# Context attention of the second layer: minima stored query by query, and four places in the order of the work

## The edit

The minima tensor in DRAM is laid out query by query (128 runs of 4 numbers) and no longer head by head, and `shift` with it; the copy into `spread` reads `shift` with a stride. In the first step of a unit, ScalarE issues the read-back after the value copy and no longer before it. In the second step it copies the row into `spread` after the key copy and no longer before it. In the third step TensorE makes the sums of the weights after the key tile and no longer before it.

```diff
@@ -1393,8 +1393,8 @@
         ones = s.sb("ones", [P, P])
         picked = weights_t[:, SLOTS - 2:].rearrange("p s r k q -> p (s r k q)").rearrange("p (b k d) -> p b k d", k=2, d=D)
         highest, folded_max = s.sb("highest", [P, HG, HALF]), s.sb("folded_max", [P, HG, P])
-        minima_dram = nc.dram_tensor("context_minima", (NU, HG, P), F32, kind="Internal").ap()
-        shift = s.sb("shift", [P, HG, P])
+        minima_dram = nc.dram_tensor("context_minima", (NU, P, HG), F32, kind="Internal").ap()
+        shift = s.sb("shift", [P, P, HG])
         partial = s.sb("partial", [P, 2, HG, P])
         inverse, quotient = s.sb("inverse", [P, P]), s.sb("quotient", [P, P])
         queries_t = s.sb("queries_t", [P, 2, NG, P])
@@ -1453,8 +1453,8 @@
         def pe_step(n):
             u, c = divmod(n, NCH)
             b, g = divmod(u, NG)
-            out = [("score_t", u, c)] * (u < NU) + [("sums", u - 2)] * (c == 2 and u >= 2 and u - 2 not in TALLIED)
-            out += [("key", u + 1, c)] * (u + 1 < NU) + value_tiles(n) + [("turned", u)] * (c == NCH - 1 and u < NU)
+            out = [("score_t", u, c)] * (u < NU) + [("key", u + 1, c)] * (u + 1 < NU)
+            out += [("sums", u - 2)] * (c == 2 and u >= 2 and u - 2 not in TALLIED) + value_tiles(n) + [("turned", u)] * (c == NCH - 1 and u < NU)
             out += [("attend", (n - LAG) // NCH, (n - LAG) % NCH)] * (0 <= n - LAG < NU * NCH)
             out += [("hidden", b + 1)] * (g == 2 and c == 1 and b + 1 < B) + [("query", b + 1)] * (g == 2 and c == 2 and b + 1 < B)
             return out + [("output", b - 1)] * (1 <= b < B - 1 and g == 1 and c == 3) + [("output", B - 2)] * (n == NU * NCH + 1)
@@ -1463,10 +1463,10 @@
             u, c = divmod(n, NCH)
             exps = [("exp", *divmod(n - NCH - 1, NCH), r) for r in range(HG)] * (0 <= n - NCH - 1 < NU * NCH)
             minima = [(what, u - 1) for what in ("minima_out", "minima_in")] * (c == 0 and 1 <= u <= NU)
-            out = [("copy", u, c, r) for r in range(HG)] * (u < NU) + minima[:1] + [("spread", u - 1)] * (c == 1 and 1 <= u <= NU)
+            out = [("copy", u, c, r) for r in range(HG)] * (u < NU) + minima[:1]
             values = value_tiles(n)
-            out += [("key", u + 1, c)] * (u + 1 < NU) + values[:len(values) - 1]
-            return out + exps[:2] + minima[1:] + values[-1:] + exps[2:]
+            out += [("key", u + 1, c)] * (u + 1 < NU) + [("spread", u - 1)] * (c == 1 and 1 <= u <= NU) + values[:len(values) - 1]
+            return out + exps[:2] + values[-1:] + minima[1:] + exps[2:]
 
         def dve_step(n):
             u, c = divmod(n, NCH)
@@ -1582,20 +1582,20 @@
                         if u:
 
                             act.wait_ge(shifted, u * NCH * HG)
-                        nc.scalar.copy(spread[:], shift[:]).then_inc(shift_spread, 1)
+                        nc.scalar.copy(spread[:], shift[:].rearrange("p q r -> p r q")).then_inc(shift_spread, 1)
                     elif what == "exp":
                         n, r = u * NCH + t[2], t[3]
                         act.wait_ge(shifted, n * HG + r + 1)
                         nc.scalar.activation(weights_t[:, n % SLOTS, r], weights_t[:, n % SLOTS, r], ACT.Exp).then_inc(exped, 1)
                     elif what == "minima_out":
                         act.wait_ge(minima_set, u + 1)
-                        act.dma_start(minima_dram[u].rearrange("r q -> q r"), row_min[:], allow_slow_non_contiguous=True).then_inc(minima_landed, 16)
+                        act.dma_start(minima_dram[u], row_min[:]).then_inc(minima_landed, 16)
                     elif what == "minima_in":
                         act.wait_ge(minima_landed, 16 * (u + 1))
                         if u:
                             act.wait_ge(shift_spread, u)
-                        act.dma_start(shift[:].rearrange("p r q -> p (r q)"),
-                                      broadcast(minima_dram[u].rearrange("r q -> (r q)"))).then_inc(shift_landed, 16)
+                        act.dma_start(shift[:].rearrange("p q r -> p (q r)"),
+                                      broadcast(minima_dram[u].rearrange("q r -> (q r)"))).then_inc(shift_landed, 16)
                     elif what == "key":
                         b, g = divmod(u, NG)
                         act.wait_ge(loaded, 16 * LOADS)
```

## What the kernel has to compute

```python
q = query @ Wq.T + bq
k = key @ Wk.T + bk
v = value @ Wv.T + bv
...
scores = jnp.einsum('bhtd,bhsd->bhts', q, k) * scale
attn = jax.nn.softmax(scores, axis=-1)
ctx = jnp.einsum('bhts,bhsd->bhtd', attn, v)
...
return ctx @ Wo.T + bo
```

## Baseline

| | |
|---|---|
| time, median of 3 (lowest to highest) | 3909.53 us (3907.73 to 3918.95) |
| span of the profiled execution | 3921.2 us |
| mean granted TensorE clock | 0.986 |
| busy TensorE (PE) | 3746.8 us, 96% |
| busy VectorE (DVE) | 2212.4 us, 56% |
| busy ScalarE (ACT) | 1525.4 us, 39% |
| busy GpSimd (POOL) | 1012.3 us, 26% |
| first and last write of the minima | 2455.2 and 3603.7 us |

### Profiler output for the unedited kernel

The page is one execution under the profiler, slowest core; times in us unless marked ns, Lnnn a source line. Parts: engine busy times, 40 slices in busy tenths (PEclk is TensorE's granted clock), DMA queues, the critical chain, the costliest instruction groups (busy, mean ns, idle before and its releaser), DMA issues. The chain is left out here.

```text
span 3921.2 us, 73601 instructions
## 1 busy us (share of the span) xinstructions
PE 3746.8 (96%) x29918; PEld 2714.0 (69%) x29918; DVE 2212.4 (56%) x4864; ACT 1525.4 (39%) x3725; POOL 1012.3 (26%) x857
## 2 busy tenths in 40 slices
PE   8999999999999999999999999999999999999897
PEld 4777777777777777867756556666666666667785
DVE  4555555555555545535555413676676766766557
ACT  3233222232323323224433222555555555565444
POOL 2020201011010202002221021354554554553222
PEclk9999999999999999999999999999999999999999
DMA  4112222212121212120040574212212212101100
GB/s 151 61 59 65 65 65 65 65 55 72 48 65 44 80 42 85 54 71 23 24 134 28 169 263 127 63 20 66 65 24 66 63 26 64 52 20 31 37 2 23
DMA packets 159837, 254.81 MB, mean 65 GB/s; under 512 B 28112, under 2 KB 66640, under 8 KB 157712
## 3 DMA queue, kind: packets, MB, share of 16 engines
q1 hardware_dynamic: 121872, 188.15, 15.2%
q0 software_dynamic: 13104, 47.98, 3.7%
q10 hardware_dynamic: 24528, 13.96, 1.7%
HBM read 216.97 MB, written 33.10 MB: 64 GB/s over the span
## 5 line engine op out<-in xcount | busy, mean ns | idle before, releaser
L581 PE MATMUL swishmax_attended<-swishmax_weights_t,swishmax_context 128*128 128x128 f32 x4096 | 520.1, 275 | 3.4 <-DVE swishmax_values_t L505 3.4
L1561 POOL TENSOR_TENSOR context_partial<-context_partial,context_weights_t 128x512 f32<-128x512 f32 x300 | 382.4, 1275 | 466.4 <-ACT context_weights_t L1589 449.9
L435 ACT ACTIVATE swishmax_xes<-swishmax_score,swishmax_neg_max 128x512 f32<-128x512 f32 x256 | 177.1, 694 | 806.9 <-DVE swishmax_neg_max L470 806.9
L581 PEld LDWEIGHTS swishmax_attended<-swishmax_weights_t,swishmax_context 128*128 128x128 f32 x4096 | 487.9, 192 | 3.8 <-issue 3.8
L1770 PE MATMUL context_bank<-ahead_stream,ahead_staged 128*128 128x512 f32 x1024 | 485.3, 617 | 3.1 <-PEq L1138 1.7
L595 PE MATMUL swishmax_bank<-ahead_stream,ahead_w 128*128 128x512 f32 x1024 | 464.2, 596 | 7.4 <-DMA ahead_stream<-in_context_t_dram 7.4
L581 PE MATMUL swishmax_attended<-swishmax_weights_t,swishmax_sides 128*128 128x128 f32 x3072 | 384.9, 275 | 0.0
L581 PEld LDWEIGHTS swishmax_attended<-swishmax_weights_t,swishmax_sides 128*128 128x128 f32 x3072 | 363.6, 192 | 0.0
L1770 PEld LDWEIGHTS context_bank<-ahead_stream,ahead_staged 128*128 128x128 f32 x1024 | 189.0, 195 | 213.4 <-issue 199.0
L1779 PEld LDWEIGHTS context_bank<-ahead_w,ahead_stream 128*128 128x128 f32 x2304 | 276.9, 192 | 80.6 <-issue 55.3
L1670 DVE TENSOR_TENSOR context_weights_t<-context_weights_t,context_spread 128x512 f32<-128x512 f32 x512 | 314.7, 679 | 30.1 <-ACT context_spread L1585 25.9
(11 more groups left out here) (379 smaller groups left out, 5787.3 us busy)
## 6 DMA issues: line engine op xcount, KB each, us to landing
ahead_stream<-in_context_t_dram SPq DMA_DIRECT2D x78, 1024.0 KB, 6.1
swishmax_context<-in_context_dram POOLq DMA_DIRECT2D x32, 1024.0 KB, 5.7
swishmax_down<-_L_xattn_value_down_dram SPq DMA_DIRECT2D x64, 256.0 KB, 4.3
swishmax_up<-in_L_xattn_value_up_dram SPq DMA_DIRECT2D x32, 512.0 KB, 5.9
ahead_values<-ahead_staged SPq DMA_DIRECT2D x14, 1024.0 KB, 8.8
context_values<-ahead_values SPq DMA_DIRECT2D x56, 256.0 KB, 3.2
experts_w<-in_L_ffn_W_dram SPq DMA_DIRECT2D x16, 512.0 KB, 12.4
context_shift<-context_minima ACTq DMA_DIRECT2D x32, 256.0 KB, 4.8
```

The costliest lines, as they stand in the source:

```text
L435: nc.scalar.activation(xes[:, n % XES, r, :], score[r][:], ACT.Exp, bias=neg_max[:, e, r, c:c + 1]).then_inc(exped, 1)
L581: last = nc.tensor.matmul(product(i)[:, m, :], side(left, c, k, m), weights_t[:, n % 2, right, k, :], start=c == 0 and k == 0 and m == 0 a ...
L1561: link(nc.gpsimd.tensor_tensor(acc, acc, w_t[:, :, k, :], ALU.add))
```

## Forecast, written ahead of the run

The prediction took TensorE to set the pace in the second layer's context attention, delayed by a chain starting on ScalarE. 72 us won less 30 us given back made 42 us net, so 3867 us, between 3828 and 3904 us.

## Timing with the edit

Change in run time: -2.3%.

The changed kernel takes 3821.47 us (median; 3819.55 to 3829.65) against 3912.91 us of the kernel before, a ratio of 0.977 with a 95% interval of 0.976 to 0.979.

A forecast was written before the change was run, and what follows sets the result against it.

The forecast's parts named there:

- 72 us won: Second layer's context attention: hidden transposes' wait, most of the score tiles' waits and slow key tiles removed, together about 72 us.
- 30 us given back: Fourth chunk's score tile: sums behind the key tile delay the third chunk's maxima, about 1 us in each of 31 units.
- a shorter write: Minima write to DRAM: 128 runs of four numbers land several microseconds sooner than the 10 us of 512 single numbers.
- the wait of the hidden transposes for key copies: TensorE, transposes of the hidden rows: they no longer wait 24.8 us for key copies.
- the score tiles' waits for maxima: TensorE, score tiles: most of their 21.9 us of waits for maxima goes.
- slow key tiles: TensorE, key tile behind the late score tile: about 20 units lose 1.2 us each (4.92 less 3.70), 25 us.
- the value copy ahead of the wait: ScalarE's queue: value copy placed before the wait for the minima write, counted toward the gain, no size of its own.
- the key copy ahead of the broadcast's wait: ScalarE's queue: key copy placed before the wait for the broadcast row, counted toward the gain, no size of its own.
- The feared loss: Fourth score tile waits 3.7 us more in all 31 units, 115 us against 72, kernel 3952 us; slower: chance 0.07.
- The strided row copy: ScalarE's copy of the row now reads with a stride; counted as nothing.

## Afterwards

### Why the prediction was right in direction and wrong in size

The prediction was 3867 us, a gain of 42 us made of 72 us won and 30 us given back. Measured were 91 us between the medians (3912.91 and 3821.47), and 95.3 us in the stage between the first and the last write of the minima.

**The main cause.** The minima of each unit go to DRAM as 128 runs of four numbers and no longer as 512 single numbers. The write now lands 1.4 us after its issue, where ScalarE had been released about 10 us after it (issued at 2718.04, released at about 2728.6, in one unit). Ahead of its value copies alone that had held ScalarE for 104.5 us, in 22 of 32 units. With the new layout alone, every order as before, the kernel took 3790.37 us, a ratio of 0.965 to the 3922.61 us of the kernel before in the same set of runs, and the stage fell from 1148.5 to 1020.3 us. This step, a shorter write that lets the score copies and maxima come in time, was right. The read-back's median landing also fell, from 4.8 to 3.3 us in that kernel; its share was not measured by itself.

**The failed step: the gain of 72 us was mis-sized; it measured 128.2 us.** (Between the medians it is 132.2 us; the stage before was traced once, and its executions differ by up to 27 us.) The prediction added the wait of the hidden transposes for key copies (24.8 us), most of the score tiles' waits for maxima (21.9 us), and 25 us for slow key tiles. TensorE's rows in the stage, before against the new layout alone, give:

| part | us won |
|---|---|
| score tiles, wait | 29.0 - 3.9 = 25.1 |
| score tiles, busy | 185.1 - 146.4 = 38.7 |
| hidden transposes, wait and busy | 24.8 + 1.6 = 26.4 |
| key tiles, busy | 455.9 - 445.3 = 10.6 |
| sums, wait and busy | 11.1 + 1.5 = 12.6 |
| value tiles, wait and busy | 9.6 + 2.6 = 12.2 |

These make 125.6 us of the 128.2. The largest part was left out: a score tile that starts as the maxima come in, head after head, takes about 2.05 us and not 1.17 us, so its cost is not only the 0.7 to 0.9 us of wait in front of it. That stretch is not the clock: in the changed kernel 22 score tiles waited, and each took about 2.06 us at a granted clock of 1.00. The waits of the sums and of the value tiles were left out too.

The slow key tile was priced too high: the 4.92 us of one unit were taken for 20 units, and all key tiles of the stage together won 10.6 us. The prediction put the slow tile down to late maxima; the rows show a lower clock. In the kernel before, the granted clock fell to 0.50, the lower level of 1.2 GHz, from 2735.7 to 2739.0 us, after TensorE had waited 0.93 us and within a wait of 0.48 us, and was back at 1.00 (2.4 GHz) from 2739.0 us. So 2.49 us of that tile ran at half speed, which by estimate is the 1.2 us it was slow. Over the stage the clock rose from 0.98 to 1.00. By estimate 0.02 of 1148.5 us is 23 us for all tiles together, near the 25 us that were put on the key tiles, which is chance.

**The moves.** The prediction counted the value copy ahead of the wait and the key copy ahead of the broadcast's wait among what brings the gain. They bring none: with the three moves and the old write, the kernel was slower, at 1.004 of before. ScalarE's wait for the write only moved, from the value copy to the exponentials (146.4 us, 31 times). TensorE idled 5.5 us less in the stage and was busy 24.6 us longer, at a granted clock of 0.96 in place of 0.98.

**What is given back.** About 30 us were expected, 1 us in each unit, from the sums behind the key tile. Measured: 32.9 us, the stage with the whole change (1053.2 us) less that with the layout alone. The place was right, the fourth score tile behind the third chunk's maxima; that the size agrees is in part luck. In 22 units, not 31, that tile waits about 0.7 us and then takes 2.06 us, which makes 34.9 us over the layout alone (14.8 of wait, and 166.5 less 146.4 of busy time). In one unit the kernel before shows the same, 0.70 and 2.05 us: this is a gain that is not collected, and not 1 us more of waiting. Nor is it the sums alone. The row copied behind the key copy costs 25.4 us by itself, because VectorE then waits for it (47.6 us in the stage). With the row copy put back and the sums left late, the stage was 1053.3 us, as with both moves. The two delays meet at the same maxima, and the later one counts. The feared loss, the full 3.7 us in every unit, did not come: VectorE waited at most 1.3 us for the sums in the changed kernel, and at most 2.9 us with the row copy put back.

**The strided row copy.** It was counted as nothing, and takes 1.09 us where it took 0.59 us. With the new layout alone, where the row copy stands ahead of the key copy, TensorE shows no wait that follows from it.

### What to carry to other kernels

Price a small DMA by its number of runs, and lay the DRAM side out so that each partition writes one run; where an engine's queue holds back all its work on such a write, as ScalarE's did here, that can matter more than the order of the list (128.2 us won against none). Once the wait is gone, test again each move that was made to hide it: here the row copy and the sums cost 33 us. When two late items feed the same point, undoing one alone shows little, so try each with the other undone. And a wait that ends piece by piece also stretches the work behind it, so count busy time as well as idle time.

### What the hardware showed

- 512 writes of one number: about 10 us from the issue until the waiting ScalarE went on (8.3 to 11.4 us in 32 units). 128 writes of four numbers, the same 2 KB: 1.4 us from issue to landing.
- The last operation of the heads on VectorE, 128 x 128 numbers, takes 0.29 us, but 1.34 us when it meets GpSimd's add. In the kernel with the new layout alone 22 of the 32 meet an add and take 1.34 or 1.35 us, and the ten others 0.28 or 0.29. The two start together and end together (timeline, start us, us):

```profile
2674.03 1.35 DVE L1678 TENSOR_SCALAR context_heads_t<-context_quotient,context_bias 128x128 f32<-128x128 f32 x1
2674.04 1.26 POOL L1562 TENSOR_TENSOR context_partial<-context_partial,context_weights_t 128x512 f32<-128x512 f32 x1
```

The add takes its usual 1.27 us, so it is VectorE that waits. The Trainium skill, SBUF — State Buffer, section SBUF: two separate sides, says that VectorE in some modes and GpSimd take a shared pair of ports in turn, and that whichever starts first has it for the whole instruction. The rows agree that one waits for the whole of the other; they do not show the mode, nor who came first, as VectorE's row begins 0.01 us earlier. With the sums late this operation no longer meets the add (0.29 us in all 32 units of the changed kernel), which saves 1.05 us (1.34 less 0.29) of the delay that they cost.

- ScalarE's copy of the row, 128 x 512 numbers, takes 1.09 us with a stride of four numbers on the source and 0.59 us without. The Trainium skill, SBUF — State Buffer, section Door 1: The DMA port swizzle, says that SBUF has lines of 16 bytes and that each access that crosses to a new line costs. Four numbers are 16 bytes, so that every number here begins a new line, and the two durations agree with that. The same note names 4 fp32 as how far one can stride for free; at a stride of exactly four, this copy was not free.
